# A selective scan whose decay lives in three PSUM banks, the middle one shared by neighbouring states

## The chip, the core and the metric

The kernel runs on one core of a Trainium2 chip. The core has five engines that run side by side and wait for each other through semaphores: TensorE (PE, matrix products), VectorE (DVE), ScalarE (ACT), GpSimd (POOL) and SyncE (SP, which here issues transfers). PSUM, the small memory that TensorE writes its results to, has eight banks per partition; a bank holds 512 numbers of four bytes. The metric is the time of the whole program on the device, in microseconds (us), less is better.

## What is computed

The program is two layers of a transformer-like block over 2 x 1024 tokens of width 512: a state-space mixer, a feed-forward net on half of the tokens, an attention and a mixture of experts. The change is in the mixer alone, in its recurrence over the tokens. Cut to that, the reference says:

```python
dA = exp(delta[..., None] * A)                     # A = -exp(A_log): 16 states of each of 1024 channels
state = dA * state + (delta * u)[..., None] * B    # one step per token, 1024 tokens, 2 batch rows
y = sum over the 16 states of state * C
y = (y + u * D) * silu(z)
```

All of it is computed in four-byte floats.

## The kernel before

The stage is `selective_scan` (lines 462 to 677). The 1024 channels are eight tiles of 128 partitions. A **group** is one channel tile `c` and one batch row `b`, so there are 16 groups, and each walks the 16 states `n` one after the other. For one state, over 1024 tokens at once:

- ScalarE forms the decay exp(delta x a) with one activation of 128 x 1024 into PSUM (line 582). `delta` is the same for all states of a group, `a` is a number per partition.
- GpSimd forms the input, du x B (`inp`, line 596), from rows of B that SyncE had spread over the partitions by transfers (line 532).
- VectorE runs the recurrence h = decay x h + inp along the tokens, one instruction (the **scan**, line 611).
- TensorE spreads C over the partitions into `ps_c` by a product with a selection matrix (the **spread**, line 655), and VectorE multiplies it onto h (`hc`, line 635).
- TensorE adds `hc` of all 16 states up in `ps_y`, by a product with the identity (line 673).

VectorE's order is written out by hand: the scan of state n + 1 stands ahead of the `hc` of state n. A group therefore begins with two scans in a row (states 0 and 1), goes on as hc(0), scan(2), hc(1), scan(3), ..., and ends with hc(14), hc(15). After hc(1) of the next group stands `finish` of the group before (lines 619 and 623): it adds u x D to `ps_y`, multiplies by the gate, and so gives `ps_y` free. TensorE waits for that (line 670) ahead of its first sum of the group, and behind this sum stands the spread of state 2.

All groups but the first and the last are written in a loop (line 510), so there the values that an engine waits for are worked out from the loop's counter; in the first and the last group they are constants. The scan waits for three things in this order: the decay (`exp_ok`, line 608), the input (`inp_ok`) and a free buffer of h (`hc_ok`).

PSUM holds `decay` with two places of 1024 numbers, four banks; `ps_c` and `ps_y` take two each, so all eight are in use. The state n takes place n % 2. Its activation waits until the scan that last read this place, that of state n - 2, is done (line 581).

Of the kernel before, what the change touches and what calls it, by code (L numbers as in the profile page):

```python
# [11 lines left out]
ACT = mybir.ActivationFunctionType  # L12
AX = mybir.AxisListType

P = 128
B, L, D = 2, 1024, 512
# [8 lines left out]
Z = 1  # L25
# [436 lines left out]
def selective_scan(nc, a, w_out):  # L462
# [3 lines left out]

    NB, R, NH_, RD = 8, 4, 4, 2
    AHEAD = 4  # L470
    N = D_STATE
    with Scope(nc, "scan") as s:
# [5 lines left out]
        a_cur = s.sb("a_cur", [P, B, N])  # L478
        d_cur = s.sb("d_cur", [P, B])
        delta = s.sb("delta", [P, B, L])  # L480
# [5 lines left out]
        inp = s.sb("inp", [P, R, L])  # L486
        h = s.sb("h", [P, NH_, L])
        hc = s.sb("hc", [P, R, L])
        y = s.sb("y", [P, B, L])
        decay = s.ps("decay", [P, RD, L])  # L490
        ps_c = s.ps("ps_c", [P, L])
        ps_y = s.ps("ps_y", [P, L])

# [4 lines left out]
        exp_ok, inp_ok, scan_ok, hc_ok, c_full, sum_ok, skip_ok, fin_ok = (s.sem(n) for n in (  # L498
            "exp_ok", "inp_ok", "scan_ok", "hc_ok", "c_full", "sum_ok", "skip_ok", "fin_ok"))
# [7 lines left out]
        def over_groups(eng, group):  # L507

            group(0, 0, None, (0, 1))
            with eng.Fori(0, NC_T - 1) as c:  # L510
                group(c, 1, (c, 0), (c + 1, 0))
                group(c + 1, 0, (c, 1), (c + 1, 1))
            group(NC_T - 1, 1, (NC_T - 1, 0), None)
# [50 lines left out]
        @block.scalar  # L564
        def _(act):
            act.wait_ge(consts, Z + 4 * 16)
            nc.scalar.activation(a_exp[:, :], a_exp[:, :], ACT.Exp).then_inc(aexp_ok, 1)
            nc.scalar.copy(sel[:, :, :], sel32[:, :, :]).then_inc(sel_ok, 1)
            act.wait_ge(aexp_ok, Z + 1)

            def group(c, b, before, after):
                g = c * B + b

                act.wait_ge(fin_ok, Z + g - 1 + FIN)
                nc.scalar.mul(a_cur[:, b, :], a_exp[:, bass.ds(c * N, N)], -1.0).then_inc(cur_ok, 1)
                nc.scalar.copy(d_cur[:, b:b + 1], d_all[:, bass.ds(c, 1)]).then_inc(cur_ok, 1)
                act.wait_ge(cur_ok, Z + (g + 1) * 2)
                act.wait_ge(g_in[b], Z + (c + 1) * G_LOADS * 16)
                for n in range(N):

                    act.wait_ge(scan_ok, Z + g * N + n + 1 + R - RD)
                    nc.scalar.activation(decay[:, n % RD, :], delta[:, b, :], ACT.Exp, scale=a_cur[:, b, n:n + 1]).then_inc(exp_ok, 1)  # L582

            over_groups(act, group)

# [14 lines left out]
        @block.vector  # L600
        def _(dve):
            nc.vector.nop().then_inc(scan_ok, R)
            nc.vector.nop().then_inc(hc_ok, NH_)
            nc.vector.nop().then_inc(fin_ok, FIN)

            def scan(U, n):

                dve.wait_ge(exp_ok, Z + U + 1)
                dve.wait_ge(inp_ok, Z + U + NB + 1)
                dve.wait_ge(hc_ok, Z + U + 1)  # L610
                nc.vector.tensor_tensor_scan(h[:, n % NH_, :], decay[:, n % RD, :], inp[:, n % R, :], 0.0,  # L611
                                             ALU.mult, ALU.add).then_inc(scan_ok, 1)

            def finish(c, b):

                g = c * B + b
                dve.wait_ge(sum_ok, Z + (g + 1) * N + R)
                dve.wait_ge(cur_ok, Z + (g + 1) * 2)
                nc.vector.scalar_tensor_tensor(out=ps_y[:, :], in0=u[:, b, :], scalar=d_cur[:, b:b + 1], in1=ps_y[:, :],
                                               op0=ALU.mult, op1=ALU.add).then_inc(skip_ok, 1)  # L620
                dve.wait_ge(y_out[b], Z + c * 16)
                dve.wait_ge(skip_ok, Z + g + 1)
                nc.vector.tensor_tensor(y[:, b, :], ps_y[:, :], sz[:, b, :], ALU.mult).then_inc(fin_ok, 1)  # L623

            def group(c, b, before, after):
                scan((c * B + b) * N, 0)
                for n in range(N):
                    U = (c * B + b) * N + n
                    if n + 1 < N:
                        scan(U + 1, n + 1)  # L630

                    dve.wait_ge(c_full, Z + U + 1)
                    dve.wait_ge(scan_ok, Z + U + R + 1)
                    dve.wait_ge(sum_ok, Z + U + 1)
                    nc.vector.tensor_tensor(hc[:, n % R, :], h[:, n % NH_, :], ps_c[:, :], ALU.mult).then_inc(hc_ok, 1)  # L635

                    if n == 1 and before:
                        finish(*before)

            over_groups(dve, group)  # L640
            finish(NC_T - 1, 1)
# [1633 lines left out]
def build(nc, a):  # L2275

    def weights(stack, name, k, n):
        return stack.enter_context(nc.sbuf_tensor(f"ahead_{name}", [P, k, n], F32))

    project_in(nc, a)  # L2280
    with ExitStack() as st:
        w_out = weights(st, "w_out", NC_T, D)
        selective_scan(nc, a, w_out)
        mix_out(nc, a, w_out)
    with ExitStack() as st:
        w1_hi, w1_lo = weights(st, "w1_hi", KD, DF), weights(st, "w1_lo", KD, DF)
        rank_tokens(nc, a, w1_hi, w1_lo)
        select_ffn(nc, a, w1_hi, w1_lo)
    attend_in(nc, a)
    with ExitStack() as st:  # L2290
        w_o, wg, wu = (weights(st, n, KD, D) for n in ("w_o", "wg_s", "wu_s"))
        wd = weights(st, "wd_s", I_SH // P, D)
        attend(nc, a, ((w_o, "w_o"), (wg, "wg_s"), (wu, "wu_s"), (wd, "wd_s")))
        attend_out(nc, a, w_o)
        shared_ffn(nc, a, wg, wu, wd)
    route_tokens(nc, a)
    experts(nc, a)
    combine(nc, a)
# [81 lines left out]
```

## Time and profile before

| | us |
|---|---|
| runs of the kernel | 3262.08, 3269.29, 3269.70 |
| their median | 3269.29 |
| the profiled execution, its own time | 3263.42 |
| its span, first to last instruction | 3261.70 |
| the scan stage in it (about 393.7 to 1334.0) | 940.3 |

The profile page gives, for each engine, the time in which it worked; the other views list instructions in order of time, or sum up who waited for whom. An engine's next instruction may begin a little before the end of the one ahead of it, as they are pipelined. A wait is put down to whatever released it last.

### The profile page before, as it was taken

How to read it: one execution, taken by the hardware profiler on the slowest of the kernel's cores; microseconds unless marked ns; L12 is line 12 of the kernel's file. 1: busy time of each engine (PE TensorE's matmuls, PEld its weight loads, DVE VectorE, ACT ScalarE, POOL GpSimd, SP SyncE). 2: the span in 40 equal slices, each digit the busy share in tenths (PEclk: the TensorE clock that was granted, in tenths of full speed). 3: DMA queues.
4: the chain of work that ended last, by engine and by line, in shares of the span. 5: the costliest groups of instructions: out<-in, count | busy, mean ns of one | idle time of the engine just before them, and what ended most of it. 6: DMA issues, size and time to landing. Idle time of an engine off the chain costs nothing. (4 is left out here: it accounts for less than half of the span.)

```text
span 3261.7 us, 35900 instructions
## 1 busy us (share of the span) xinstructions
PE 2459.0 (75%) x10577; PEld 1636.0 (50%) x10577; DVE 1893.5 (58%) x2430; ACT 992.4 (30%) x1600; POOL 979.7 (30%) x582
## 2 busy tenths in 40 slices
PE   7999466666666667672995968999997697099991
PEld 3444222222222222451562757898896576088881
DVE  5777599999999999654003426676674411211113
ACT  4455233333332332301111115555553211023220
POOL 2111366666666666103002003000000111333335
PEclk9999799899998998885997988999998799599996
DMA  3443666674766756346004459533433411567776
GB/s 138 153 153 144 228 220 197 198 230 151 230 204 178 222 179 222 128 161 255 10 19 152 168 184 293 120 66 67 103 87 111 169 66 39 195 208 245 237 240 226
DMA packets 252369, 537.85 MB, mean 165 GB/s; under 512 B 20564, under 2 KB 83300, under 8 KB 251588
## 3 DMA queue, kind: packets, MB, share of 16 engines
q1 hardware_dynamic: 240084, 494.68, 47.3%
q0 software_dynamic: 12144, 41.43, 3.3%
q8 instruction: 72, 1.18, 0.2%
q14 instruction: 69, 0.57, 0.1%
HBM read 376.46 MB, written 159.57 MB: 164 GB/s over the span
## 5 line engine op out<-in xcount | busy, mean ns | idle before, releaser
L596 POOL TENSOR_TENSOR scan_inp<-scan_du,scan_b_bc 128x1024 f32<-128x1024 f32 x256 | 600.7, 2351 | 374.3 <-DVE scan_h L611 319.6
L611 DVE TENSOR_TENSOR_SCAN scan_h<-scan_decay,scan_inp 128x1024 f32<-128x1024 f32 x256 | 582.1, 2279 | 36.2 <-POOL scan_inp L596 35.9
L673 PE MATMUL scan_ps_y<-scan_hc,scan_ident 128*128 128x512 f32 x1024 | 514.2, 626 | 76.2 <-DVE scan_y L623 76.2
L582 ACT ACTIVATE scan_decay<-scan_delta,scan_a_cur 128x1024 f32<-128x1024 f32 x256 | 286.2, 1118 | 640.0 <-DVE scan_h L611 640.0
L655 PE MATMUL scan_ps_c<-scan_cs,scan_sel 96*128 96x512 bf16 x512 | 161.0, 397 | 268.7 <-DVE scan_hc L635 236.1
L635 DVE TENSOR_TENSOR scan_hc<-scan_h,scan_ps_c 128x1024 f32<-128x1024 f32 x256 | 306.1, 1196 | 46.9 <-PE scan_ps_c L655 46.9
L673 PEld LDWEIGHTS scan_ps_y<-scan_hc,scan_ident 128*128 128x128 f32 x1024 | 203.8, 201 | 256.9 <-issue 137.6
L1399 PE MATMUL att_ps_o<-att_pT,att_v 128*128 128x128 f32 x2304 | 304.1, 278 | 0.0
L1399 PEld LDWEIGHTS att_ps_o<-att_pT,att_v 128*128 128x128 f32 x2304 | 281.7, 194 | 1.3 <-issue 0.6
L655 PEld LDWEIGHTS scan_ps_c<-scan_cs,scan_sel 96*128 96x128 bf16 x512 | 34.4, 100 | 477.4 <-DVE scan_hc L635 421.0
L1434 ACT ACTIVATE att_p<-att_sm,att_low 128x128 f32<-128x128 f32 (+7 forms) x256 | 198.9, 777 | 182.8 <-DVE att_low L1471 138.0
L1499 DVE COPY att_pT<-att_ps_t 128x512 f32<-128x512 f32 (+3 forms) x256 | 151.2, 591 | 127.0 <-PE att_ps_t L1385 124.1
L1471 DVE CUSTOM_DVE_ANT_0 att_sm<-att_ps_s,att_mask 128x128 f32<-128x128 f32 (+7 forms) x256 | 192.4, 752 | 49.3 <-PE att_ps_s L1372 47.8
L1385 PE MATMUL att_ps_t<-att_ident,att_p 128*128 128x128 f32 x1152 | 174.3, 278 | 8.1 <-ACT att_p L1434 4.8
L2186 DVE COPY moe_xT<-moe_ps_t 128x512 f32<-128x512 f32 x62 | 40.0, 686 | 236.6 <-PE moe_ps_t L2091 236.6
L1372 PE MATMUL att_ps_s<-att_kT,att_q 128*128 128x512 f32 (+3 forms) x384 | 135.1, 409 | 47.6 <-DMA att_ident<-in_c_ident 34.7
L1385 PEld LDWEIGHTS att_ps_t<-att_ident,att_p 128*128 128x128 f32 x1152 | 132.5, 142 | 33.4 <-issue 15.8
L2169 POOL TENSOR_TENSOR moe_wd_lo<-moe_wd,moe_wd_hi 128x1024 fp32r<-128x1024 f32 x31 | 72.8, 2349 | 248.5 <-ACT moe_wd_hi L2146 248.5
L273 PE MATMUL proj_ps_a<-proj_xnT,proj_w_in 128*128 128x512 f32 x320 | 140.7, 599 | 2.8 <-ACT proj_z L371 2.1
L273 PE MATMUL proj_ps_v<-proj_xnT,proj_w_in 128*128 128x512 f32 x288 | 129.2, 598 | 9.6 <-DVE proj_c_res L432 9.6
L1345 POOL COPY att_v<-att_v_rows 128x256 f32<-128x256 f32 x32 | 11.4, 399 | 393.9 <-DMA att_v_rows<-s_v 393.9
L2103 PE MATMUL moe_ps_g<-moe_xT,moe_wg 128*128 128x256 f32 x496 | 116.5, 389 | 12.2 <-DMA moe_wu<-in_wu 5.9
(277 smaller groups left out, 3999.0 us busy)
## 6 DMA issues: line engine op xcount, KB each, us to landing
scan_b_bc<-s_b SPq DMA_DIRECT2D x256, 512.0 KB, 10.6
att_q<-s_q SPq DMA_DIRECT2D x32, 512.0 KB, 13.1
att_kT<-s_k SPq DMA_DIRECT2D x32, 512.0 KB, 14.8
s_xs<-att_zeros POOLq DMA_DIRECT2D x31, 512.0 KB, 11.9
moe_xs<-s_xs SPq DMA_DIRECT2D x31, 512.0 KB, 3.9
moe_wg<-in_wg SPq DMA_DIRECT2D x31, 512.0 KB, 4.0
moe_wu<-in_wu SPq DMA_DIRECT2D x31, 512.0 KB, 4.9
moe_wd<-in_wd SPq DMA_DIRECT2D x31, 512.0 KB, 5.6
```

The lines of the kernel that those rows point to most:

```text
L273: last = nc.tensor.matmul(dst, w_in[:, k, m * P:(m + 1) * P], xnT[:, ch, k, :], start=(k == 0), stop=(k == KD - 1))
L582: nc.scalar.activation(decay[:, n % RD, :], delta[:, b, :], ACT.Exp, scale=a_cur[:, b, n:n + 1]).then_inc(exp_ok, 1)
L596: nc.gpsimd.tensor_tensor(inp[:, n % R, :], du[:, b, :], b_bc[:, k, :], ALU.mult).then_inc(inp_ok, 1)
L611: nc.vector.tensor_tensor_scan(h[:, n % NH_, :], decay[:, n % RD, :], inp[:, n % R, :], 0.0, ALU.mult, ALU.add).then_inc(scan_ok, 1)
L635: nc.vector.tensor_tensor(hc[:, n % R, :], h[:, n % NH_, :], ps_c[:, :], ALU.mult).then_inc(hc_ok, 1)
L655: last = nc.tensor.matmul(ps_c[:, half * 512:half * 512 + 512], sel[:, n % 4, :], cs[:, b, n // 4, half * 512:half * 512 + 512], start=Tru ...
L673: last = nc.tensor.matmul(ps_y[:, half * 512:half * 512 + 512], ident[:, :], hc[:, n % R, half * 512:half * 512 + 512], start=(n == 0), st ...
L1385: last = nc.tensor.transpose(ps_t[:, half, k % 4, :], p[:, u % R, k * P:(k + 1) * P], ident[:, :])
L1399: last = nc.tensor.matmul(ps_o[:, t % 2, 0:P], v[:, b, k, h, :], pT[:, u % 2, k, :], start=(h == 0 and k == 0), stop=(h == HG - 1 and k == t))
L1434: nc.scalar.activation(p[:, u % R, 0:keys], sm[:, u % R, 0:keys], ACT.Exp, bias=low[:, u % R:u % R + 1], scale=-1.0, accum_out=total[:, t ...
L1471: nc.vector.tensor_tensor_reduce(sm[:, u % R, 0:keys], ps_s[:, u % NS, 0:keys], mask[:, L - keys:L], -SCALE, HIGH, ALU.add, ALU.min, low[: ...
L1499: nc.vector.tensor_copy(pT[:, u % 2, 0:n, :], ps_t[:, 0, 0:n, :]).then_inc(e0_ok, 1)
```

## The change

`decay` becomes three banks of 512. Even states use banks 0 and 1, odd states banks 1 and 2, each with the first 512 tokens in the lower bank. So neighbouring states share bank 1. ScalarE writes each state with two activations of 128 x 512: first the half whose bank is the state's alone (bank 0 or 2), which may be written once the scan of state n - 2 is done, then the half in the shared bank, which must wait until the scan of state n - 1 is done. The second of them counts `exp_ok` up. The scan reads the two banks as one row of 1024 as before. The bank that becomes free is not used.

```diff
-    NB, R, NH_, RD = 8, 4, 4, 2
+    NB, R, NH_ = 8, 4, 4
@@
-        decay = s.ps("decay", [P, RD, L])
+        decay = s.ps("decay", [P, 3, 512])
@@
-                    act.wait_ge(scan_ok, Z + g * N + n + 1 + R - RD)
-                    nc.scalar.activation(decay[:, n % RD, :], delta[:, b, :], ACT.Exp, scale=a_cur[:, b, n:n + 1]).then_inc(exp_ok, 1)
+                    odd = n % 2
+                    for alone, half in enumerate((odd, 1 - odd)):
+
+                        act.wait_ge(scan_ok, Z + g * N + n + R - 1 + alone)
+                        last = nc.scalar.activation(decay[:, odd + half, :], delta[:, b, half * 512:half * 512 + 512], ACT.Exp,
+                                                    scale=a_cur[:, b, n:n + 1])
+                    last.then_inc(exp_ok, 1)
@@
-                nc.vector.tensor_tensor_scan(h[:, n % NH_, :], decay[:, n % RD, :], inp[:, n % R, :], 0.0,
+                nc.vector.tensor_tensor_scan(h[:, n % NH_, :], decay[:, n % 2:n % 2 + 2, :].rearrange("p a t -> p (a t)"), inp[:, n % R, :], 0.0,
                                              ALU.mult, ALU.add).then_inc(scan_ok, 1)
```

`scan_ok` starts at Z + R, so a wait for Z + R + k means that the first k scans are done.

## Rows read from the trace of the kernel before

**Rows 1.** Busy time by engine in the scan stage (columns in its heading)

```profile
core 0: us, PE busy (x) PEld busy (x) DVE busy (x) ACT busy (x) POOL busy (x), PEclk, DMA share, GB/s
393.70:1334.00 940.30, 627.40 (x1536) 238.02 (x1534) 887.60 (x543) 289.43 (x286) 600.75 (x256) 0.92 0.64 199
```

**Rows 2.** VectorE's groups of instructions in the stage: busy, mean, idle before

```profile
L611 DVE TENSOR_TENSOR_SCAN scan_h<-scan_decay,scan_inp 128x1024 f32<-128x1024 f32 x256 | 582.1, 2279 | 36.2 <-POOL scan_inp L596 35.9 <-issue 0.4
L635 DVE TENSOR_TENSOR scan_hc<-scan_h,scan_ps_c 128x1024 f32<-128x1024 f32 x256 | 306.1, 1196 | 46.9 <-PE scan_ps_c L655 46.9
```

**Rows 3.** Waits of the stage: us in total, times, longest

```profile
ACT scan_decay L582 <- DVE scan_h L611: 640.0, 254, 5.0
...
DVE scan_hc L635 <- PE scan_ps_c L655: 46.9, 31, 2.7
DVE scan_h L611 <- POOL scan_inp L596: 35.9, 1, 35.9
```

**Rows 4.** Order of time inside a group: start, us, engine, line [idle before]

```profile
588.05 2.28 DVE L611 TENSOR_TENSOR_SCAN scan_h<-scan_decay,scan_inp 128x1024 f32<-128x1024 f32 x1
...
590.25 1.19 DVE L635 TENSOR_TENSOR scan_hc<-scan_h,scan_ps_c 128x1024 f32<-128x1024 f32 x1
590.36 1.12 ACT L582 ACTIVATE scan_decay<-scan_delta,scan_a_cur 128x1024 f32<-128x1024 f32 x1 [2.19 <-DVE scan_h L611]
...
591.36 2.28 DVE L611 TENSOR_TENSOR_SCAN scan_h<-scan_decay,scan_inp 128x1024 f32<-128x1024 f32 x1
```

**Rows 5.** Order of time from the end of one group to the next

```profile
565.09 1.19 DVE L635 TENSOR_TENSOR scan_hc<-scan_h,scan_ps_c 128x1024 f32<-128x1024 f32 x1
...
566.34 0.60 PE L655 MATMUL scan_ps_c<-scan_cs,scan_sel 96*128 96x512 bf16 x2 [0.99 <-DVE scan_hc L635]
...
566.98 1.22 DVE L635 TENSOR_TENSOR scan_hc<-scan_h,scan_ps_c 128x1024 f32<-128x1024 f32 x1 [0.70 <-PE scan_ps_c L655]
...
568.12 4.47 DVE L611 TENSOR_TENSOR_SCAN scan_h<-scan_decay,scan_inp 128x1024 f32<-128x1024 f32 x2
...
570.44 1.12 ACT L582 ACTIVATE scan_decay<-scan_delta,scan_a_cur 128x1024 f32<-128x1024 f32 x1 [4.12 <-DVE scan_h L611]
...
572.50 1.20 DVE L635 TENSOR_TENSOR scan_hc<-scan_h,scan_ps_c 128x1024 f32<-128x1024 f32 x1
```

**Rows 6.** Order of time around the finish of the group before

```profile
578.24 1.22 DVE L623 TENSOR_TENSOR scan_y<-scan_ps_y,scan_sz 128x1024 f32<-128x1024 f32 x1
...
579.52 3.45 PE L673 MATMUL scan_ps_y<-scan_hc,scan_ident 128*128 128x512 f32 x4 [5.16 <-DVE scan_y L623]
...
582.80 0.60 PE L655 MATMUL scan_ps_c<-scan_cs,scan_sel 96*128 96x512 bf16 x2
...
583.24 1.88 PE L673 MATMUL scan_ps_y<-scan_hc,scan_ident 128*128 128x512 f32 x4
...
583.60 1.22 DVE L635 TENSOR_TENSOR scan_hc<-scan_h,scan_ps_c 128x1024 f32<-128x1024 f32 x1 [1.93 <-PE scan_ps_c L655]
```

**Rows 7.** Order of time at the start of the first group

```profile
393.69 2.15 ACT L582 ACTIVATE scan_decay<-scan_delta,scan_a_cur 128x1024 f32<-128x1024 f32 x2
...
396.32 2.29 DVE L611 TENSOR_TENSOR_SCAN scan_h<-scan_decay,scan_inp 128x1024 f32<-128x1024 f32 x1 [35.86 <-POOL scan_inp L596]
...
398.65 1.12 ACT L582 ACTIVATE scan_decay<-scan_delta,scan_a_cur 128x1024 f32<-128x1024 f32 x1 [2.80 <-DVE scan_h L611]
398.98 2.29 DVE L611 TENSOR_TENSOR_SCAN scan_h<-scan_decay,scan_inp 128x1024 f32<-128x1024 f32 x1 [0.37 <-issue]
```

**Rows 8.** ScalarE's groups by shape: busy, mean ns of one

```profile
L582 ACT ACTIVATE scan_decay<-scan_delta,scan_a_cur 128x1024 f32<-128x1024 f32 x256 | 286.2, 1118 | 640.0 <-DVE scan_h L611 640.0
...
L1434 ACT ACTIVATE att_p<-att_sm,att_low 128x1024 f32<-128x1024 f32 x32 | 36.9, 1154 | 35.6 <-PE att_ps_o L1399 23.2 <-DVE att_low L1471 12.4
...
L1434 ACT ACTIVATE att_p<-att_sm,att_low 128x512 f32<-128x512 f32 x32 | 23.2, 724 | 19.3 <-DVE att_low L1471 19.3
```

**Rows 9.** VectorE in order of time: shortest and longest wait after a finish

```profile
1170.73 1.22 DVE L635 TENSOR_TENSOR scan_hc<-scan_h,scan_ps_c 128x1024 f32<-128x1024 f32 x1 [1.89 <-PE scan_ps_c L655]
...
1229.76 1.22 DVE L635 TENSOR_TENSOR scan_hc<-scan_h,scan_ps_c 128x1024 f32<-128x1024 f32 x1 [2.69 <-PE scan_ps_c L655]
```

## The prediction, made before the changed kernel was built or timed

> **What bounds the kernel now.** I read the stage's busy times first, because the change touches one stage alone. In its 940.3 us VectorE works 887.6, ScalarE 289.4 [rows 1]. So VectorE sets the pace, and ScalarE has more than two thirds of the stage to spare. Next come VectorE's own rows. Of its work, 256 scans of 2.279 us and 256 `hc` of 1.196 us make nearly all; idle it is 35.9 us ahead of the very first scan, which waits for GpSimd's first input, and 46.9 us in 31 waits ahead of `hc` for TensorE's spread [rows 2, 3]. No wait of VectorE for ScalarE stands in the list. ScalarE in turn waits 640.0 us for scans [rows 3]. So the exponentials are always early today, and the question for the change is by how much they stay early, place by place.
>
> For that I read the order of time. **Inside a group** a scan ends at 588.05 + 2.28 = 590.33, ScalarE starts its next exponential at 590.36, 0.03 us later, and VectorE starts the next scan at 591.36, after an `hc` [rows 4]. A scan's end and the start of the next are 1.03 us apart. **At the start of a group** the two scans of states 0 and 1 stand together: 4.47 us for both, so the second started at 568.12 + 4.47 - 2.28 = 570.31, 0.09 us before the first one's end at 570.40 [rows 5]. Nothing lies between them. All 15 groups behind the first have such a row, of 4.46 or 4.47 us; this one stands for them.
>
> **The change, part by part.** *What is removed:* a bank, which nothing uses, so nothing. *The scan* reads the same 1024 numbers from two adjoining banks in the same order: 2.28 us before and after. *ScalarE's work* grows: two halves for one whole. A half of 512 columns is not in the stage's rows. Its lower end is half of the whole, 1.118 / 2 = 0.56 us; its upper end is the only exponential of that width, 0.724 us, which also sums its row and writes elsewhere [rows 8]. Between 1024 and 512 columns that line loses 1.154 - 0.724 = 0.43 us, so I take 1.118 - 0.43 = 0.69 us for the half, an estimate from these rows. 256 times (2 x 0.69 - 1.12) is 67 us more work on an engine that idles 640, hidden as long as the waits below hold.
>
> The rule of the Trainium skill that speaks against the cut is in Advanced Engine Details and Errata, The Read-Write Bubble: memory latency lies bare between two ScalarE instructions, so tiles should be large, 512 or 1024 elements. The row shows less: two exponentials back to back took 2.15 us where one takes 1.12, so they overlap [rows 7]. By the figures of ScalarE: Activation LUTs, What ACT_TABLE_LOAD costs, a half with one per-partition operand would be about 0.71 us (an estimate), and the sum below would grow by 0.3 us.
>
> *The moved wait* is what counts. The half in the shared bank of state n may start only when the scan of n - 1 is done; before, the whole exponential started one scan earlier. Behind ScalarE's wait stands only the other half of the next state, which waits for the same scan. On VectorE a scan may now wait for that half, and queued behind it are all of `hc`, the next scans and the `finish`; for these wait TensorE's spreads and sums, GpSimd's next inputs and, through them, SyncE's loads and the store of y. None of those is late today except TensorE after a finish (below), and they all move along with VectorE.
>
> How long from the half's end to the scan's start? The nearest rows: `hc` started 0.04 us after a spread's end (566.34 + 0.60 to 566.98) [rows 5], and in another place 0.20 us after it (582.80 + 0.60 to 583.60) [rows 6]. In the second, the awaited spread was the first of three waits in a loop, with the other two behind it; the decay is likewise the first of the scan's three waits. So I take 0.20 in the loop and 0.04 in the last group, where the waits are constants.
>
> *Inside a group:* 0.03 + 0.69 + 0.20 = 0.92 us from a scan's end to the earliest start of the next, against 1.03. The `hc` between the scans (1.19 us) covers it, with 0.11 us left. Cost nothing; without this cover every 0.1 us would cost about 194 x 0.1 = 19 us (12 states of 15 groups, 14 of the first; the others have a finish or a longer wait in between).
>
> *State 1 of every group:* no `hc` lies between scans 0 and 1, so the half is bare. In the loop: scan 0 ends at 570.40, ScalarE starts at 570.44 [rows 5], ends at 571.13, scan 1 starts at 571.33 instead of 570.31: 1.02 us. Bounds: 0.86 with 0.04 us of handing over; with a half of 0.56 us 0.13 less, with 0.724 0.03 more. The last group: 0.86. The first: ScalarE starts at 398.65, so scan 1 starts at 398.65 + 0.69 + 0.04 = 399.38 instead of 398.98 [rows 7], 0.40 us.
>
> *State 0 of a group* has hc(14), a wait of 0.70 and hc(15) ahead of it [rows 5], nearly 3 us: hidden.
>
> *After a finish* TensorE starts the first sum cold: four products take 3.45 us instead of 1.88 [rows 6], nearly twice; the stage's mean granted clock of 0.92 [rows 1] says that some of it runs at 1.2 GHz, not 2.4. hc(2) waits for what follows. The sixteen waits at a group's end are 0.70 each (as in rows 5), so the other fifteen sum to 46.9 - 11.2 = 35.7, 2.38 on average, from 1.89 to 2.69 [rows 3, 9], depending on when the clock comes back. A finish that comes a microsecond later in each group changes that pattern: between 15 x (1.89 - 2.38) = -7.3 and 15 x (2.69 - 2.38) = +4.7 us. I take 0, as the rows of before spread over the whole range and nothing ties the new pattern to one end.
>
> **Sum:** 0.40 + 14 x 1.02 + 0.86 = 15.5 us. On the profiled execution: 3263.4 + 15.5 = 3278.9. Its own time is 5.9 below the median of the three runs, and one of these lies as low; I put the sum on the mean of all four times (3266.1): **3281.6 us**, 0.47% more. A measurement of this kernel can tell about 0.3%, 9.8 us, from no change.
>
> **Rivals.**
> - *The halves are bare in every state.* If a half takes over 0.80 us, or the handing over longer, the 0.11 us are gone inside the group. At 0.90 us: 194 x 0.10 + 16 x 0.21 = 23 us on top, 3304. For it: the margin is small. Against: no row of 512 columns comes near it, 0.724 is the most [rows 8]. The skill's bubble between instructions would act this way; the overlap in the trace speaks against it here. Chance 0.09.
> - *Not slower that can be told: TensorE gives half of it back.* The place is the first sum after a finish. If the later finish meets an earlier return of the clock in all groups, hc(2) waits 1.89 us each time: 15.5 - 7.3 = +8.2, 3274. It decides from an average wait of 2.00 us on (15.5 - 15 x 0.38 = 9.8). For it: waits of 1.89 and 1.93 are there [rows 6, 9]. Against: in before they are a few of fifteen, and the group's length has to change for them to line up. Chance 0.13.
> - *The change does nothing,* because the second half doesn't wait for the scan just ahead, or VectorE's loss is taken up by a later wait: 3266. Against: the wait for that scan is in the code, bank 1 allows no other order, and both waits of a group, for the spread of state 15 and after the finish, begin from VectorE's own instructions, so they move with it [rows 5, 6]. Chance 0.05.
>
> **How the numbers follow.** The forecast has 0.71, with its own range 3276 to 3286; the rivals 0.09, 0.13 and 0.05; 0.02 are left for a gain by chance in later stages. Low end: the lowest run plus the give-back, 3262.1 + 8.2 = 3270. High end: the highest run, the sum, the longer waits and a little of the bare halves, 3269.7 + 15.5 + 4.7 + 2 = 3292. Slower by over 0.3%: 0.71 + 0.09 = 0.80, less a little for the forecast's lower bounds on a low run, 0.78. Within: 0.13 + 0.05 and that little, 0.20. Faster: 0.02.
>
> **What would show it.** In the profile after, VectorE's list of waits should have a new entry, the scan on ScalarE's decay, 16 times and about 11 to 15 us in all, each 0.9 to 1.0 us and each at state 1; the half should read 0.69 us, 512 times; scans inside a group should still follow each other by 1.03 us; the 31 waits for the spread should sum to 40 to 52 us. The prediction is wrong if the new waits are hundreds (first rival), if there are none, or if the sum of the spread waits falls to near 40.

## The result and the profile after

The changed kernel takes 3282.7 us (median of five runs, 3277.7 to 3287.7), before 3269.3: a ratio of 1.0049, with a 95% interval of 1.0032 to 1.0066. Run again later on one chip with the kernel before, it took 3284.0 against 3263.9, a ratio of 1.0054 (1.0040 to 1.0068). The forecast was 3281.6 us, or 0.47% more.

VectorE's and ScalarE's groups of the scan stage in the changed kernel, which answer to [rows 2] and [rows 8] (line, engine, operation, count | busy us, mean ns | idle before and its releaser):

```profile
L616 DVE TENSOR_TENSOR_SCAN scan_h<-scan_decay,scan_inp 128x1024 f32<-128x1024 f32 x256 | 583.8, 2280 | 50.7 <-POOL scan_inp L601 36.3 <-ACT scan_decay L585 14.3
L585 ACT ACTIVATE scan_decay<-scan_delta,scan_a_cur 128x512 f32<-128x512 f32 x512 | 334.2, 683 | 611.5 <-DVE scan_h L616 608.2 <-ACT scan_d_cur L576 3.2
L640 DVE TENSOR_TENSOR scan_hc<-scan_h,scan_ps_c 128x1024 f32<-128x1024 f32 x256 | 306.1, 1196 | 47.8 <-PE scan_ps_c L660 47.8
```

The scan and `hc` cost what they did. A half takes 0.683 us, so that ScalarE works 48 us more (286.2 to 334.2) and still waits over 600. New is one entry ahead of the scan: 14.3 us of idle time that ScalarE ended. VectorE's waits of the stage, beside [rows 3] (us in total, times, longest):

```profile
DVE scan_hc L640 <- PE scan_ps_c L660: 47.8, 31, 2.7
DVE scan_h L616 <- POOL scan_inp L601: 36.3, 1, 36.3
DVE scan_h L616 <- ACT scan_decay L585: 14.3, 16, 0.9
```

Sixteen waits, one for each group. Where they are is seen in the order of time from one group to the next, beside [rows 5] (VectorE's and ScalarE's lines alone; start, us, engine, line [idle before]):

```profile
631.90 1.22 DVE L640 TENSOR_TENSOR scan_hc<-scan_h,scan_ps_c 128x1024 f32<-128x1024 f32 x1 [0.70 <-PE scan_ps_c L660]
633.04 2.28 DVE L616 TENSOR_TENSOR_SCAN scan_h<-scan_decay,scan_inp 128x1024 f32<-128x1024 f32 x1
...
635.36 1.30 ACT L585 ACTIVATE scan_decay<-scan_delta,scan_a_cur 128x512 f32<-128x512 f32 x2 [3.93 <-DVE scan_h L616]
636.24 2.29 DVE L616 TENSOR_TENSOR_SCAN scan_h<-scan_decay,scan_inp 128x1024 f32<-128x1024 f32 x1 [0.92 <-ACT scan_decay L585]
638.45 1.20 DVE L640 TENSOR_TENSOR scan_hc<-scan_h,scan_ps_c 128x1024 f32<-128x1024 f32 x1
638.56 1.30 ACT L585 ACTIVATE scan_decay<-scan_delta,scan_a_cur 128x512 f32<-128x512 f32 x2 [1.91 <-DVE scan_h L616]
639.56 2.28 DVE L616 TENSOR_TENSOR_SCAN scan_h<-scan_decay,scan_inp 128x1024 f32<-128x1024 f32 x1
```

Scan 0 ends at 633.04 + 2.28 = 635.32; ScalarE starts 0.04 us later, writes state 1's shared half and, right behind it, a half of state 2 (1.30 us for the two). Scan 1 starts 0.92 us after scan 0's end, where before it started 0.08 to 0.09 ahead of it: 1.00 us lost. Between scans 1 and 2 an `hc` stands, and the next scan starts at 639.56, 1.03 us after the end of the one ahead (636.24 + 2.29 = 638.53), as before.

From the start of the first scan to the end of the last y the stage took 940.1 us before and 956.6 after, 16.5 more. The profiled executions as a whole differ by 24.3 us of span (3261.7 to 3285.9); the other 7.8 us lie outside the stage, in code that the change doesn't touch, 2.1 of them ahead of the first scan (396.32 against 398.41). Over the ten profiles of this study, of kernels that differ in this stage alone, that rest of the span was 2318.7 to 2329.4 us, with no order by kernel: 2329.4 in the first experiment below, whose stage is as long as before's, 2321.8 in one that is as slow as the changed kernel. So the stage is the measure for small effects; no run tells what moves the rest.

### The profile page after: what moved, and what is told of

The parts are those of the page before. It is cut to its first block and busy times, and to the rows that moved or that the text cites. A ratio compares the mean times of both kernels' runs of the same rounds, so it can differ in the third digit from the quotient of the medians.

```text
span 3285.9 us, 36170 instructions
## 1 busy us (share of the span) xinstructions
PE 2469.5 (75%) x10577; PEld 1639.6 (50%) x10577; DVE 1895.0 (58%) x2430; ACT 1040.4 (32%) x1856; POOL 980.6 (30%) x582
## 5 line engine op out<-in xcount | busy, mean ns | idle before, releaser
L585 ACT ACTIVATE scan_decay<-scan_delta,scan_a_cur 128x512 f32<-128x512 f32 x512 | 334.2, 683 | 611.5 <-DVE scan_h L616 608.2
L640 DVE TENSOR_TENSOR scan_hc<-scan_h,scan_ps_c 128x1024 f32<-128x1024 f32 x256 | 306.1, 1196 | 47.8 <-PE scan_ps_c L660 47.8
```

What stands on the lines that cost most here:

```text
L585: last = nc.scalar.activation(decay[:, odd + half, :], delta[:, b, half * 512:half * 512 + 512], ACT.Exp, scale=a_cur[:, b, n:n + 1])
```

## The experiments

Four questions stood: whether the cut into halves costs anything by itself; whether the margin inside a group is what the sum said; whether state 1's wait is all of it; and whether one `hc` between the two scans would cover it. The runs behind these ask what sets the hand-over from ScalarE to VectorE, what the wait after a finish is worth, and how much of the total belongs to the change. Line numbers in the rows are each kernel's own.

**The cut alone.** Four banks and the old wait, with two halves for each state:

```diff
                     act.wait_ge(scan_ok, Z + g * N + n + 1 + R - RD)
-                    nc.scalar.activation(decay[:, n % RD, :], delta[:, b, :], ACT.Exp, scale=a_cur[:, b, n:n + 1]).then_inc(exp_ok, 1)
+                    for half in range(2):
+                        last = nc.scalar.activation(decay[:, n % RD, half * 512:half * 512 + 512], delta[:, b, half * 512:half * 512 + 512], ACT.Exp,
+                                                    scale=a_cur[:, b, n:n + 1])
+                    last.then_inc(exp_ok, 1)
```

> The kernel before with only the cut: each state's decay is written by two activations of 128x512 into the state's own two banks of four, both behind the old wait. Theory (only the wait of state 1's shared half for the scan ahead of it costs): no new wait of VectorE for ScalarE, scans 0 and 1 of a group again start 0.08 to 0.09 us before the end of the one ahead (first group 0.4 us after), time as before within 0.2%. Rival (512 shorter activations instead of 256 cost by themselves, through ScalarE's extra 48 us of work or its writes beside VectorE's): about as slow as the changed kernel, +15 us, scan or hc rows longer than 2.28 and 1.196 us.

Measured: 3266.2 us against 3264.7, a ratio of 1.0005 (0.9994 to 1.0016). VectorE's two groups in it:

```profile
L614 DVE TENSOR_TENSOR_SCAN scan_h<-scan_decay,scan_inp 128x1024 f32<-128x1024 f32 x256 | 582.1, 2279 | 36.4 <-POOL scan_inp L599 36.0 <-issue 0.4
L638 DVE TENSOR_TENSOR scan_hc<-scan_h,scan_ps_c 128x1024 f32<-128x1024 f32 x256 | 306.1, 1196 | 46.7 <-PE scan_ps_c L658 46.7
```

No wait for ScalarE, the same means, a stage of 940.0 us. Twice as many activations cost no time that can be told here; ScalarE has the room.

**Both halves held back.** The changed kernel, but the bank that is the state's alone must wait as well:

```diff
-                        act.wait_ge(scan_ok, Z + g * N + n + R - 1 + alone)
+                        act.wait_ge(scan_ok, Z + g * N + n + R)
```

> The changed kernel with the other half held back as well: both halves of state n wait for the scan of state n-1, so the shared half ends one activation later. Theory (what counts is the time from a scan's end to the end of the shared half, 0.03 + 0.68 us, plus 0.19 us of handing over, against 1.03 us of cover by an hc): now 0.03 + 0.68 + 0.60 + 0.19 = 1.50 us, so scans inside a group follow each other by 1.50 instead of 1.03 us in the about 194 places that have one hc between them, and scans 0 and 1 by 1.50 instead of 0.92: 194 x 0.47 + 16 x 0.58 = +100 us on the changed kernel, give or take 15, and over 200 waits of VectorE for ScalarE. Rival (the cover is much longer than one hc, the change costs for another reason): little or nothing on top, under 20 us.

Measured: 3390.3 us in its one run, a stage of 1061.6, 105 more than the changed kernel's. VectorE's wait for ScalarE, and the order of time inside a group (VectorE's and ScalarE's lines alone):

```profile
DVE scan_h L616 <- ACT scan_decay L585: 99.8, 210, 1.5
```

```profile
611.11 2.28 DVE L616 TENSOR_TENSOR_SCAN scan_h<-scan_decay,scan_inp 128x1024 f32<-128x1024 f32 x1
613.30 1.19 DVE L640 TENSOR_TENSOR scan_hc<-scan_h,scan_ps_c 128x1024 f32<-128x1024 f32 x1
613.42 1.30 ACT L585 ACTIVATE scan_decay<-scan_delta,scan_a_cur 128x512 f32<-128x512 f32 x2 [4.81 <-DVE scan_h L616]
614.91 2.29 DVE L616 TENSOR_TENSOR_SCAN scan_h<-scan_decay,scan_inp 128x1024 f32<-128x1024 f32 x1 [0.41 <-ACT scan_decay L585]
```

From the scan's end at 613.39 to the next start at 614.91 are 1.52 us; 0.03 + 1.30 + 0.19 is the same. In the 26 places of the first and the last group it is 1.36 to 1.37. There are 210 waits, the 16 of state 1 and the 194 that the prediction counted. So one `hc` covers one half behind a scan's end, 0.92 us against 1.03, and not two. What keeps the changed kernel from this price is that the half in the free bank is written before that scan ends.

**State 1's wait alone.** Four banks, so nothing is shared; two halves behind the old wait, and one wait more, in state 1 of each group:

```diff
                     for half in range(2):
+                        if half and n == 1:
+                            act.wait_ge(scan_ok, Z + g * N + n + R)
                         last = nc.scalar.activation(decay[:, n % RD, half * 512:half * 512 + 512], delta[:, b, half * 512:half * 512 + 512], ACT.Exp,
```

> Four banks and two halves for each state, all behind the old wait, but with one wait more: the second half of state 1 of each group waits for scan 0, though its bank is free. Theory (this wait alone is the change's cost): scans 0 and 1 follow by 0.92 us in the loop, 0.76 in the first and last group, 16 waits of VectorE for ScalarE of 14.3 us, all else as before, time +15 us on the kernel before, 0.3 to 0.6%. Rival (part of the cost comes from the waits of the other states or from sharing a bank): clearly less than the changed kernel run beside it.

Measured: 3278.6 us against 3263.9, a ratio of 1.0050 (1.0034 to 1.0065), where the changed kernel beside it had 1.0054. Its stage is 955.8 us, the changed kernel's in its second profile 955.8 as well. The wait:

```profile
DVE scan_h L616 <- ACT scan_decay L585: 14.3, 16, 0.9
```

The same 14.3 us in the same 16 places. So state 1's wait gives the whole loss without a shared bank; for the shared bank as such and for the waits of the other states nothing is left beyond the 0.8 us by which the changed kernel's own two stages differ (956.6 and 955.8).

**One `hc` between the two scans.** On the kernel before and on the changed one, VectorE's order goes on over the border of the groups: scan 0 of the next group ahead of hc(15), not behind it.

```diff
-                scan((c * B + b) * N, 0)
+                if not before:
+                    scan((c * B + b) * N, 0)
@@
-                    if n + 1 < N:
-                        scan(U + 1, n + 1)
+                    if n + 1 < N or after:
+                        scan(U + 1, (n + 1) % N)
```

With four banks:

> The kernel before (four banks, whole activations) with one change of VectorE's order: scan 0 of the next group stands ahead of hc(15) of this one, so scans and hc alternate over the groups' borders as well, and two scans never stand together except in the very first group. Theory: the 0.70 us that hc(15) waits for its spread is hidden behind scan 0, 15 times, 10.5 us faster than before, and the waits after a finish move by up to 5 us either way: 3254 to 3264. Rival (the wait comes back elsewhere, at the finish): no change.

With three:

> The changed kernel (three banks, halves) with the same change of VectorE's order: hc(15) of the group before now lies between scans 0 and 1. Theory (the loss is state 1's bare half, one per group, and any hc covers it): VectorE's waits for ScalarE fall from 16 to 1 (that of the first group, 0.8 us), scans 0 and 1 follow by 1.03 us, and the time is that of the kernel before with the same order, within 0.2%, some 25 us under the changed kernel. Rival (three banks or halves cost something else as well): about 15 us above the kernel before with the same order.

Measured side by side: 3253.6 us with four banks, just under the expected range, a ratio to before of 0.9965 (0.9953 to 0.9977), and 3256.5 with three, 0.9977 (0.9967 to 0.9987). The waits of the stage, first with four banks, then with three:

```profile
DVE scan_hc L636 <- PE scan_ps_c L656: 38.1, 16, 2.7
```

```profile
DVE scan_hc L641 <- PE scan_ps_c L661: 37.0, 16, 2.5
...
DVE scan_h L616 <- ACT scan_decay L585: 0.8, 1, 0.8
```

With three banks, 15 of the 16 waits for ScalarE are gone; the one left is the first group's, where no group stands ahead. Fifteen of the 31 waits for the spread are gone in both, those of 0.70 us ahead of hc(15), now hidden behind scan 0. The stages take 930.1 and 929.3 us, so with this order the three banks cost nothing in the stage; the 2.9 us between the medians are within what the rest of the span varies by. Both are faster than before. So the loss needs both, the wait for the scan just ahead and two scans in a row; with an `hc` between them three banks serve as well as four.

**The decay's wait last.** The changed kernel, with the scan's three waits in another order:

```diff
-                dve.wait_ge(exp_ok, Z + U + 1)
                 dve.wait_ge(inp_ok, Z + U + NB + 1)
                 dve.wait_ge(hc_ok, Z + U + 1)
+                dve.wait_ge(exp_ok, Z + U + 1)
```

> The changed kernel with the scan's three waits in another order: input, free buffer of h, and the decay last instead of first. Theory (of the 0.92 us between scans 0 and 1, 0.20 are the handing over, because two more waits follow the decay's): with the decay's wait last the scan starts 0.04 us after the half, so in the loop scans 0 and 1 follow by 0.76 us, as they do in the first and last group, and VectorE's 16 waits for ScalarE sum to about 12.1 instead of 14.3 us. Rival (the place of the wait does not matter, the loop's working out of values does): 0.9 us and 14.3 as in the changed kernel.

Measured: 3284.2 us in one run; neither number came. The wait and the start of the first group:

```profile
DVE scan_h L616 <- ACT scan_decay L585: 13.7, 16, 1.2
```

```profile
398.68 2.29 DVE L616 TENSOR_TENSOR_SCAN scan_h<-scan_decay,scan_inp 128x1024 f32<-128x1024 f32 x1 [35.91 <-POOL scan_inp L601]
402.19 2.29 DVE L616 TENSOR_TENSOR_SCAN scan_h<-scan_decay,scan_inp 128x1024 f32<-128x1024 f32 x1 [1.22 <-ACT scan_decay L585]
```

In the loop the two scans were 0.83 us apart instead of 0.92, half of the expected gain; in the last group 0.86 instead of 0.76, and in the first 1.22 instead of 0.76. So the place of the wait matters, but not as the theory had it; where it shortens the loop it lengthens the others. What sets the hand-over, the time from the half's end to the scan's start, beyond this is left open; the new order is worth 0.6 us of waits in all here.

**The wait after a finish.** The order with four banks, and besides TensorE's spread of state 2 ahead of its wait for the finish:

```diff
                     if n + 1 < N:
-                        spread(c, b, n + 1)
+                        if not (n == 1 and before):
+                            spread(c, b, n + 1)
                     elif after:
                         spread(*after, 0)
+                    if n == 0 and before:
+                        spread(c, b, 2)
                     if n == 0:
                         pe.wait_ge(fin_ok, Z + g + FIN)
```

> The kernel before with scan 0 of the next group ahead of hc(15), as run alone already, and with TensorE's spread of state 2 ahead of the wait for the finish instead of behind the first sum. Theory (hc(2) waits 1.9 to 2.7 us after a finish because its spread stands behind the first sum, which runs at the low clock): hc(2) waits no longer, the second spread behind the two first sums makes hc(3) wait 0 to 0.6 us, so of 37 us of waits for the spread at most 10 are left: 25 to 35 us faster than the order alone, 3218 to 3230. Rival (TensorE's backlog after a finish is the limit, the wait moves on to hc(3) and hc(4)): under 10 us faster.

Measured: 3233.4 us against 3263.9, a ratio of 0.9906 (0.9891 to 0.9922); the stage is 910.0, 20.1 less than with the order alone. The waits, and the order of time after one finish (VectorE's and TensorE's lines alone):

```profile
DVE scan_hc L636 <- PE scan_ps_c L656: 18.1, 16, 1.9
```

```profile
632.19 1.23 DVE L623 TENSOR_TENSOR scan_y<-scan_ps_y,scan_sz 128x1024 f32<-128x1024 f32 x1
633.33 2.28 DVE L611 TENSOR_TENSOR_SCAN scan_h<-scan_decay,scan_inp 128x1024 f32<-128x1024 f32 x1
633.47 6.25 PE L677 MATMUL scan_ps_y<-scan_hc,scan_ident 128*128 128x512 f32 x8 [1.85 <-DVE scan_y L623]
635.53 1.19 DVE L636 TENSOR_TENSOR scan_hc<-scan_h,scan_ps_c 128x1024 f32<-128x1024 f32 x1
636.64 2.28 DVE L611 TENSOR_TENSOR_SCAN scan_h<-scan_decay,scan_inp 128x1024 f32<-128x1024 f32 x1
639.56 0.60 PE L656 MATMUL scan_ps_c<-scan_cs,scan_sel 96*128 96x512 bf16 x2
...
640.35 1.22 DVE L636 TENSOR_TENSOR scan_hc<-scan_h,scan_ps_c 128x1024 f32<-128x1024 f32 x1 [1.43 <-PE scan_ps_c L656]
```

hc(2) no longer waits, as the theory said. But the two first sums together take 6.25 us, against 1.88 each later, and the spread of state 3 stands behind both: hc(3) waits 1.2 us on average (18.1 over 15 groups and one of the 0.70 kind, so 17.4 / 15), from 0.3 to 1.9. In the rows above, TensorE's granted clock was 0.50, the level of 1.2 GHz, from 633.47 to 636.60, 0.67 on average from there to 639.70, and 1.00 behind it; it was down already ahead of the sums (0.56 from 631.60 to 633.40), where TensorE stood idle for 1.85 us. The gain was 20 us and not 25 to 35: the theory named the wait rightly and underrated what TensorE's slow start leaves behind it; the rival's backlog is real too, and about half of the wait came back at hc(3). This is the fastest version of the study; it keeps the four banks.

**The changed kernel again,** unaltered:

> The changed kernel once more beside the kernel before on the same chip, to see what of the profiled execution's 24 us belongs to the change. Theory: the scan stage is 15 to 17 us longer than before's 940 us in every profile, the rest of the span varies by several us between executions of either kernel; ratio 1.004 to 1.006. Rival (the change slows later stages as well): the rest of the span is 5 to 8 us longer again, ratio over 1.006.

Measured: a ratio of 1.0054 (1.0040 to 1.0068), the stage 955.8 us, 15.7 more than before's, and the rest 2327.4. That rest is 5.8 us above the one of before's only profile, as the rival had it; but with the cut alone, whose stage is that of before, it was 2329.4, and with state 1's wait, which gives the changed kernel's stage, 2321.8. So no run shows that the change slows other stages. Why the medians differ by 20.1 us here, 4.4 more than the stages, stays open; the interval, 13 to 22 us, holds the stage's 15.7.

## Why the prediction held, point by point, and where a step of it missed

- *Scan, and ScalarE's work.* The scan stayed at 2.28 us. The half was estimated at 0.69 and took 0.683; the extra work, forecast as 67 us, came as 48, mostly because the 0.69 and 1.12 of the sum leave out that the activations overlap. It is hidden, as the run with the cut alone shows.
- *The added instruction.* Two halves follow each other in 1.30 us where one takes 0.68 to 0.69, so they overlap; against 1.12 for the whole, the cut still costs ScalarE 0.18 us for each state. By the Trainium skill's page Advanced Engine Details and Errata, The Read-Write Bubble, memory latency lies bare between two ScalarE instructions. The trace agrees that one more instruction costs ScalarE time, but shows no gap between the two halves. By the Trainium skill's page ScalarE: Activation LUTs, What ACT_TABLE_LOAD costs, the half would be about 0.71 us (an estimate); it took 0.683.
- *State 1.* Forecast 1.02 us in the loop, 0.40 in the first group, 0.86 in the last; measured 1.00, 0.39 (0.76 instead of 0.37 after scan 0) and 0.84. With 14 x 1.00 that is 15.2 against 15.5, and with the 0.9 us after a finish below, 16.1 of the stage's 16.5. The new waits were expected at 0.9 to 1.0 us each; in the first and the last group they are 0.76. The hand-over of 0.20 us in the loop and 0.04 outside, chosen from two far rows, was right in size, 0.19 and 0.03 to 0.04; the reason given for it, the place among the waits, was only half borne out when that place was changed, so the size was in part luck.
- *Inside a group.* The margin of 0.11 us held at all 194 places, where the next scan follows 1.02 to 1.04 us after the end of the one ahead, and the run with both halves late shows the price beyond it. This was the first rival's point; it did not come.
- *After a finish.* Taken as 0 between -7.3 and +4.7. The waits sum to 47.8 - 11.2 = 36.6 us against 35.7: +0.9, and +0.1 when the changed kernel was run again. That they came out near 0 was not derived; the prediction took 0 for want of a reason for either end. The second rival, that TensorE gives 7 us back, needed all fifteen at 1.89; in the changed kernel they run from 1.9 to 2.69, by turns long and short over most of the stage. Two of them:

```profile
650.30 1.22 DVE L640 TENSOR_TENSOR scan_hc<-scan_h,scan_ps_c 128x1024 f32<-128x1024 f32 x1 [2.69 <-PE scan_ps_c L660]
...
709.93 1.22 DVE L640 TENSOR_TENSOR scan_hc<-scan_h,scan_ps_c 128x1024 f32<-128x1024 f32 x1 [2.27 <-PE scan_ps_c L660]
```

- *The change does nothing:* excluded by the 16 waits and the stage, 16.5 and 15.7 us longer in its two profiles.
- *The base.* The sum was put on the mean of four times, 3266.1. Later sessions gave the kernel before 3264.7 and 3263.9, so that base was nearer than the first median; the changed kernel's two medians, 3282.7 and 3284.0, stand 1.1 and 2.4 us above the forecast. So close a hit has luck in it: beside the kernel before, the medians differ by 13.4 and by 20.1 us, and it is the stage that bears out the 15.5.

## What to carry to other kernels

A buffer that two neighbours share costs nothing where other work of the consuming engine stands between them and lasts longer than the refill (here 1.03 us against 0.92), and its full price where they meet; look for the one place in the loop where the pattern breaks, here two scans in a row at a group's border. Write the part that is free first, and put the shared part right behind the event that frees it. Before paying for a buffer, look at the order: one instruction moved over the border took the loss away, and three banks then took 0.23% less time than the kernel before; with its four banks the same move gained 0.35%.

## What was not expected of the hardware

The hand-over from one engine to another isn't one number: on VectorE, the start of a scan lay 0.03 to 0.04 us behind the end of the half that it waited for in the first and last group, 0.19 in the loop, and with the decay's wait last about 0.1 in both the loop and the last group and 0.50 in the first (there scan 0 ends at 400.97, the half, by its usual 0.03 + 0.69, at 401.69, the scan starts at 402.19). And TensorE's slow start after an idle stretch need not be over with one sum: in the rows shown two took 6.25 us where 3.76 would do at the rate of the later ones, while in [rows 6] the second sum already took 1.88.
